# Attending one unit later in a fused convolution-attention and expert kernel

**Profile.** One profiled execution on the slowest core, in us unless ns is written; L12 is line 12 of the kernel. 1 busy time (PEld: TensorE's weight loads), 2 busy tenths in 40 slices (PEclk: granted clock), 3 DMA queues, 4 the chain that ended last, 5 costly groups with the idle time before them and its releaser, 6 DMA issues. The chain is left out here.

```text
span 2813.0 us, 40620 instructions
## 1 busy us (share of the span) xinstructions
PE 2697.0 (96%) x13976; PEld 1789.2 (64%) x13976; DVE 1730.5 (62%) x3150; ACT 1579.3 (56%) x2809; POOL 440.7 (16%) x349
## 2 busy tenths in 40 slices
PE   6989999999999999999999978999999999999998
PEld 4435556455556545555555536788888888888886
DVE  6556656566566566666666535566666666666665
ACT  1555666656665666656656654455555555555553
POOL 3213204104214113114122231000000000000000
PEclk7999999999999999999999998999999999999999
DMA  4121123213212223132141230001010110101000
GB/s 118 38 46 39 39 46 85 55 44 84 46 43 79 46 56 83 30 85 60 24 106 24 78 125 31 30 8 38 8 37 15 37 37 7 37 7 37 7 22 15
DMA packets 40496, 130.46 MB, mean 46 GB/s; under 512 B 6777, under 2 KB 16129, under 8 KB 35073
## 3 DMA queue, kind: packets, MB, share of 16 engines
q1 hardware_dynamic: 36112, 112.59, 14.7%
q0 software_dynamic: 4208, 15.73, 2.2%
HBM read 43.89 MB, written 33.55 MB: 28 GB/s over the span
## 5 line engine op out<-in xcount | busy, mean ns | idle before, releaser
L1452 DVE TENSOR_REDUCE row_max<-bank 128x1 f32<-128x512 f32 x1024 | 654.9, 685 | 407.1 <-PE bank L819 396.0
L1218 ACT ACTIVATE prob<-bank 128x512 f32<-128x512 f32 x1024 | 556.6, 596 | 268.6 <-PE bank L873 264.8
L855 PE MATMUL bank<-prob,v 128*32 128x512 f32 x2048 | 500.2, 610 | 0.0
L855 PE MATMUL bank<-prob,ones 128*32 128x512 f32 x2048 | 499.5, 610 | 0.0
L819 PE MATMUL bank<-stack 96*128 96x512 f32 x1024 | 405.8, 466 | 13.9 <-DVE row_max L1452 5.0
L873 PE MATMUL bank<-stack 98*128 98x512 f32 x1024 | 375.3, 434 | 21.0 <-ACT prob L1218 11.1
L1946 ACT ACTIVATE z<-z,norm_shift,norm_scale 128x512 f32<-128x512 f32 x256 | 199.5, 779 | 263.9 <-DVE h_lo L1996 261.4
L819 PEld LDWEIGHTS bank<-stack 96*128 96x128 f32 x1024 | 183.4, 191 | 232.6 <-issue 145.9
L1935 ACT ACTIVATE z<-z,norm_shift,norm_scale 128x512 f32<-128x512 f32 x256 | 199.3, 778 | 229.0 <-DVE h_lo L1981 167.0
L1981 DVE TENSOR_TENSOR h_lo<-z,h_hi 128x512 fp32r<-128x512 f32 x256 | 176.6, 690 | 228.8 <-ACT h_hi L1937 228.7
L873 PEld LDWEIGHTS bank<-stack 98*128 98x128 f32 x1024 | 188.1, 190 | 127.8 <-ACT prob L1218 52.6
(11 more groups left out here) (230 smaller groups left out, 4279.4 us busy)
## 6 DMA issues: line engine op xcount, KB each, us to landing
stack<-qk_parts SPq DMA_DIRECT2D x192, 256.0 KB, 4.9
xin<-x SPq DMA_DIRECT2D x8, 1024.0 KB, 5.0
x<-x SPq DMA_DIRECT2D x8, 1024.0 KB, 4.9
tokens_after_attention<-x SPq DMA_DIRECT2D x8, 1024.0 KB, 4.3
x_normed<-tokens_normed SPq DMA_DIRECT2D x8, 1024.0 KB, 4.8
tokens<-tokens_after_attention SPq DMA_DIRECT2D x8, 1024.0 KB, 4.8
out<-tokens POOLq DMA_DIRECT2D x16, 512.0 KB, 3.2
normed_sum_over_batches<-xn_padded POOLq DMA_DIRECT2D x7, 1024.0 KB, 11.7
```

Source lines behind the costliest of these rows:

```text
L855: last = pe.matmul(O[half][col:col + HD, :], ones[:, 0:HD] if i else v[:, t, h * HD:(h + 1) * HD], prob[:, u % 4, ab, :], start=t == 0, st ...
L1218: act.activation(prob[:, u % 4, ab, :], T[ab].tile[:, :], ACT.Exp, scale=HEAD_SCALE)\
L1452: dve.tensor_reduce(mx[:, h % 2, t, half:half + 1], M[MAX_BANK[(h, t, half)]].tile[:, :], AXX, ALU.max).then_inc(M[MAX_BANK[(h, t, half)]] ...
```

**Starting point.**

- time, median of 3 runs: 2809.7 us (2807.4 to 2811.17)
- the profiled execution: 2814.6 us, span 2813.0 us
- TensorE busy: 2697.0 us (96%)
- VectorE busy: 1730.5 us (62%)
- ScalarE busy: 1579.3 us (56%)
- GpSimd busy: 440.7 us (16%)
- from 70 to 1660 us, most of the attention phase: TensorE busy 1528.44 of 1590.00 us

**Reference program.**

```python
# layer 0, per image: 8 heads of 32 channels over 1024 positions (x is 8 x 256 x 32 x 32)
qkv = einsum('bchw,oc->bohw', gn(x), qkv_w) + qkv_b
attn = softmax(q @ k.T / sqrt(32)); attn_out = attn @ v
v_diff = L_hat @ L_hat @ L_hat @ v            # a fixed 1024 x 1024 operator
x = x + proj(alpha * attn_out + (1 - alpha) * v_diff)
# layer 1, per image, tokens t (1024 x 256):
t = t + window_attention(ln(t))               # 3 neighbours on each side
t = t + experts(ln(t))                        # 8 experts of three 256 x 256 layers, softly gated
```

**Modification.** At odd units TensorE attends the units three and two back, instead of two and one back. In unit 1 nothing is attended, and the two last units of a turn are attended at its end.

```diff
                     scores(b, pair, u)
                     if u % 2 and n > 1:
-                        for last in (n - 2, n - 1):
+                        for last in (n - 3, n - 2):
                             attend(b, *divmod(last, UNITS), ahead)
-                    elif u % 2:
-                        attend(b, 0, 0, ahead)
...
-                attend(b, PAIRS - 1, UNITS - 1, ahead)
+                for u in (UNITS - 2, UNITS - 1):
+                    attend(b, PAIRS - 1, u, ahead)
```

**Predicted.** The prediction took TensorE to bound the kernel. Four costly drains of 0.5 us in each of 8 turns gave 16 us; less 5 us given back, about 11 us slower: 2820 us, range 2809 to 2832.

**Effect.** New time over old: 1.0067, so slower.

The changed kernel takes 2828.86 us (median of 4 runs, 2825.66 to 2829.61) against 2808.55 us before (4 runs, 2807.05 to 2811.17): a ratio of 1.0067, 95% interval [1.0054, 1.0079], so 20 us slower.

The account below looks back on a forecast made before the run.

Parts of the forecast that it names:

- about 0.55 us of delay: Unit 9, third turn: drain starts after the second attend, so the exponentials behind it start about 0.55 us later, on TensorE's path.
- The part given back: At the transpose waiting for row maxima (21.3 us in 25 waits): VectorE catches up meanwhile, so 5 us are taken off.
- The gross loss: At the seven drains inside a turn: four costly ones of 0.5 us each, over 8 turns 16 us.
- A projection as cover: After a half's drain: where a projection stands in between, nothing is lost; no separate size given.
- The turn: Unit 1 and the turn's end: one attend per turn moves between them, no work added or removed; no cost counted.

**Why the direction was right and the size half of what came.**

A turn's 64 units are tiles of 128 keys, and eight of them sum up one half of the queries in one bank. The main cause: the attend that finishes a half's sum now comes second in its odd unit, so ScalarE's drain, which takes the finished sum out of its bank, starts one attend (0.9 us) later, and TensorE has no attend left to do meanwhile. Exchanging the two attends in the seven units of a turn in which a half is finished, in the kernel before and with nothing else changed, made it slower by 0.61% [0.38%, 0.85%], against 0.67% [0.54%, 0.79%] of the whole change, with the same longer intervals at the same units (an interval is the time from a unit's first score matmul to that of the next unit). Putting one attend of the next half behind the finishing one in the changed kernel brought it back to a ratio of 0.9999 [0.9987, 1.0011]. All the intervals that the change had lengthened inside the turn went back to the times of before or below; new waits behind the units left with one attend, 1.4 us per turn by the shortest intervals, do not show in that time.

- **Which side and where: right.** The forecast was 2820 us from 2809.7, slower with a chance of 0.65, and 2828.86 us lies in its range of 2809 to 2832. It said that no attend waits any less, that the drain is what shifts, and that the exponentials behind it are short of slack. In the stretch that it worked out, the third turn's unit 9, TensorE's wait at the scores of unit 11 went from 0.34 to 0.80 us, so 0.46 us more, where about 0.55 us of delay was expected.
- **ScalarE takes its work in order.** The exponentials of the next unit follow the drain at once (the drain's copy starts at 497.68 and lasts 0.68, the exponentials start at 498.26). The Trainium skill, "PSUM — Partial Sum Buffer", section "Engine vs sequencer instructions", calls ScalarE's queue strictly first in, first out, and this trace agrees.
- **The part given back: wrong.** The forecast took 5 us off, since VectorE would catch up on row maxima while TensorE waits. TensorE's wait for those maxima was 21.3 us in 25 waits before, and 21.3 us in 25 waits after. Nothing was given back. That a wait exists later on the same engine doesn't mean that it shrinks: the intervals of the units in which those waits fall did not get shorter (unit 14 is 2.04 us in both, unit 62 is 1.62 us in both).
- **The gross loss: too small.** Four drains of 0.5 us were to cost 2.0 us per turn. Five cost 2.85 us per turn: 0.45 us after unit 9, 0.70 after unit 25, 0.59 after unit 33, 0.25 after unit 41, 0.86 after unit 57. The two of units 17 and 49 cost nothing: the units behind them kept their intervals (3.76 us in unit 18, 2.6 us in unit 50).
- **A projection as cover: wrong.** The forecast held that nothing is lost where a projection stands between the drain and the next scores. In units 34 and 42 the projection itself writes the bank that the drain empties, and so waits for the drain; these two intervals grew by 0.59 and 0.25 us. With an attend put back behind the finishing one in units 33 and 41 alone, both intervals returned to the times of before, and the kernel took 0.38% [0.26%, 0.51%] more than before, instead of 0.67%.
- **The turn: not counted.** The attend moved from unit 1 to the turn's end was taken as neutral. Unit 1 got 1.19 us shorter and the turn's end 0.83 us longer, so the move gained 0.36 us per turn. This miss hid part of the one on the gross loss, by luck.

The sum as measured is 2.85 - 0.36 = 2.5 us per turn, times 8 turns 20 us, against 20.3 us between the medians. The forecast's 11 us lacked the 5 us that it took off and about 0.5 us per turn.

Moving the drain of units 9, 25 and 57 behind the next exponentials in ScalarE's order, in the changed kernel, did not help: it was 0.75% [0.58%, 0.91%] slower than before. It took the waits at the scores of units 11, 27 and 59 back to what they were, and made TensorE wait elsewhere, above all for the group means in unit 12 (interval 2.72 instead of 1.39 us), as the window attention's exponential then came later and VectorE waited for it.

**What to carry to other kernels.**

When a pipeline's lag is shifted, look at the steps at which an accumulation ends, and not at the steady state alone: what counts is how much work the producer still has between the last matmul of a bank and the point at which it needs the drained bank, or what stands behind the drain on the other engine. Group the units so that the finishing one comes first and independent work follows. Don't subtract a hoped-for recovery from a cost unless the trace shows that the later wait is set by something that the delay doesn't move.

**What was not expected of the hardware.**

TensorE's granted clock stood at half (0.50, the 1.2 GHz level, in 920.20 to 923.60 us of the kernel before) in the middle of the attention phase, while its matmuls filled all 3.40 us and the DMA engines were busy to 0.99. In the 3.40 us ahead of that the matmuls filled 2.49 us at a granted clock of 1.00. In the profiled execution of before such a stretch fell into unit 17 of three turns, in that of after into unit 17 of one; in one of these turns of before the unit was 5.39 us long, against 3.84 us in a turn without one. In the third turn of before, from 513 to 519 us, the DMA engines were busy to 0.94 around the same unit and the granted clock was 1.00. No run here shows what sets it off. It is enough to hide or feign half of a change of 0.7% between two single profiles, so the intervals of like units, taken over several turns, were the safer reading.
